# Self attention rows placed by TensorE instead of spilled and packed; rows of maxima and denominators issued by ScalarE

**Profile.** One profiled execution on the slowest core, in us unless ns is written; L12 is line 12 of the kernel. 1 busy time (PEld: TensorE's weight loads), 2 busy tenths in 40 slices (PEclk: granted clock), 3 DMA queues, 4 the chain that ended last, 5 costly groups with the idle time before them and its releaser, 6 DMA issues. The chain is left out here.

```text
span 955.7 us, 15668 instructions; the slowest of 8 cores (941.1 to 955.7 us)
## 1 busy us (share of the span) xinstructions
PE 766.2 (80%) x4595; PEld 376.2 (39%) x4595; DVE 460.3 (48%) x787; ACT 417.1 (44%) x892; POOL 165.3 (17%) x231
## 2 busy tenths in 40 slices
PE   5738688869999976876979878674569989996998
PEld 3413233212223343344636545561112222246898
DVE  2236576657860045563463464232978866004311
ACT  1503334647768822332525346021037868860121
POOL 3411013121302114220050140111010011002200
PEclk7856778879999997797999979885559999996999
DMA  6578612720100018300000000037940072307000
GB/s 138 130 137 124 103 28 68 110 59 27 54 8 10 14 28 248 117 3 4 4 4 1 4 3 1 6 50 135 120 65 4 2 192 68 138 1 195 5 1 13
DMA packets 64606, 57.80 MB, mean 60 GB/s; under 512 B 24497, under 2 KB 54830, under 8 KB 64526
## 3 DMA queue, kind: packets, MB, share of 16 engines
q1 hardware_dynamic: 63950, 56.67, 28.6%
q10 hardware_dynamic: 576, 0.13, 0.1%
HBM read 45.19 MB, written 8.41 MB: 56 GB/s over the span
## 5 line engine op out<-in xcount | busy, mean ns | idle before, releaser
L774 DVE TENSOR_REDUCE first_mx<-first_ps 128x2 f32<-128x1024 f32 (+4 forms) x136 | 144.2, 1096 | 69.2 <-PE first_ps L835 39.8
L749 ACT ACTIVATE first_prob<-first_ps 128x512 f32<-128x512 f32 (+4 forms) x272 | 136.7, 562 | 84.0 <-PE first_ps L861 43.5
L774 DVE TENSOR_REDUCE last_mx<-last_ps 128x2 f32<-128x1024 f32 (+1 forms) x104 | 117.2, 1180 | 33.7 <-PE last_ps L835 33.4
L749 ACT ACTIVATE last_prob<-last_ps 128x512 f32<-128x512 f32 (+1 forms) x208 | 112.0, 598 | 41.1 <-PE last_ps L858 40.2
L858 PE MATMUL last_ps<-last_late_qpack,last_late_kpack 112*128 112x512 bf16 (+1 forms) x208 | 67.8, 399 | 3.3 <-DMA last_late_qpack<-last_m_rows 2.7
L858 PE MATMUL first_ps<-first_cross_qpack,first_cross_kpack 112*128 112x512 bf16 (+1 forms) x208 | 67.4, 396 | 2.0 <-ACT first_prob L749 1.8
L835 PE MATMUL last_ps<-last_late_kpack,last_late_qpack 48*128 48x512 bf16 (+1 forms) x256 | 45.4, 410 | 22.0 <-DVE last_mx L774 19.5
L835 PE MATMUL first_ps<-first_cross_kpack,first_cross_qpack 48*128 48x512 bf16 (+1 forms) x256 | 39.8, 359 | 26.4 <-DVE first_mx L774 11.6
L873 PE MATMUL last_ps<-last_prob,all_late_vals 128*17 128x256 f32 (+3 forms) x560 | 59.9, 501 | 1.1 <-ACT last_sums L736 0.9
L873 PE MATMUL first_ps<-first_prob,first_cross_vals 128*17 128x512 f32 (+2 forms) x536 | 58.4, 509 | 0.2
L1733 PE MATMUL local_ps<-local_wqkv,local_hT 128*128 128x512 f32 x96 | 49.0, 653 | 9.4 <-DMA local_wqkv<-in_L_ffn_wqkv 5.0
(11 more groups left out here) (307 smaller groups left out, 1173.9 us busy)
## 6 DMA issues: line engine op xcount, KB each, us to landing
tail_w<-in_L_ffn_W SPq DMA_DIRECT2D x8, 1024.0 KB, 9.1
first_cross_kpack<-cross_kspill SPq DMA_DIRECT2D x24, 200.1 KB, 10.4
last_late_kpack<-late_kspill SPq DMA_DIRECT2D x24, 200.1 KB, 11.1
moe_w<-in_L_ffn_W SPq DMA_DIRECT2D x8, 512.0 KB, 7.9
local_w<-in_L_ffn_w SPq DMA_DIRECT2D x2, 1364.0 KB
late_kspill<-first_beside_parts SPq DMA_DIRECT2D x6, 300.8 KB, 3.1
first_rden<-first_den_spill SPq DMA_DIRECT2D x28, 64.0 KB, 2.1
first_self_qpack<-self_qspill SPq DMA_DIRECT2D x24, 64.0 KB, 2.4
```

The lines of the kernel that those rows point to most:

```text
L749: nc.scalar.activation(prob[0:rows, i % PROBS, q0:T], ps[0:rows, SCORE_BANK + i % S2_RING, q0:T], ACT.Exp, scale=SCALE).then_inc(exp_done, 1)
L774: nc.vector.tensor_reduce(out, src, AX_X, ALU.max).then_inc(jobs.taken["dve"], 1)
```

**Starting point.**

| what | value |
|---|---|
| time, median of 3 runs | 959.62 us (958.22 to 979.43) |
| the profiled execution's own time | 957.3 us |
| its span on the slowest core | 955.7 us |
| TensorE busy | 766.2 us (80%) |
| VectorE busy | 460.3 us (48%) |
| ScalarE busy | 417.1 us (44%) |
| GpSimd busy | 165.3 us (17%) |
| DMA packets, bytes | 64606, 57.80 MB |

**Reference program.**

```
x = x + y0, with y0 = (causal self attention of LN(x)  +  cross attention of LN(x) to ctx) @ Wp + bp   # first
x = x + local_ffn(LN(x))           # two layers of local attention and a gated MLP                     # local
x = x + cross attention of LN(x) to ctx, with its own weights                                          # last
x = x + top-2-of-8 experts of LN(x)                                                                    # moe

x: (4, 512, 256), ctx: (4, 1601, 128), 16 heads of 16; every attention is
q, k, v = heads(src @ W + b);  y = softmax(q k^T / sqrt(16) (+ causal mask)) v
```

**Patch.** For the self attention nothing is spilled or packed. Instead TensorE multiplies the three parts in SBUF (128 channels by 512 tokens each) with 0/1 matrices (`into_...`, 128 by 112 for each head), which puts each part's 16 channels of one head onto all their rows of the pack at once; three matmuls accumulate in a PSUM bank for one head. ScalarE copies the bank of queries into `qpack`; VectorE copies that of keys into `kpack` and adds a column that is 1 on the rows of ones. There are 32 such jobs (2 halves, 8 heads, queries and keys). GpSimd clears the six matrices and ScalarE fills them with 24 small copies of the identity. The ring of parts is 6 deep instead of 8.

The block of `prepare` no longer waits for spills; ScalarE waits for them at the beginning of `attend`, and a pack waits for the spills that it reads right before it is issued. For the first attention the cross attention's packs are all issued in `attend`. ScalarE, and no longer SyncE, issues the four DMAs of each group's rows of maxima and the four of its denominators, and it runs one tiny exponential at the start of each attention. These parts hold in the later attention as well, which keeps its spills and packs.

```diff
@@ -56,7 +56,7 @@
 PROBS = 11
 LEAD_SCORES = 3
 WEIGH_HALF = T // 2
-SPLIT_RING, PREP_RING = 4, 8
+SPLIT_RING, PREP_RING = 4, 6
 WARM_UP = 12
 TAIL_HALF = T // 2
 KEY_CHUNK = 401
@@ -167,6 +167,7 @@
 
     def __init__(self, nc, ph, name, causal, vals=None, kspill=None):
         self.name, self.causal, self.keys_stored = name, causal, kspill is not None
+        self.placed = causal
         self.nk = T if causal else TC
         self.ktiles = chunks(self.nk, P)
         self.KT = len(self.ktiles)
@@ -177,13 +178,13 @@
         self.rest = self.lchunks[self.whole:]
         assert len(self.rest) <= 1 and all(NT * n <= LOOK_CHUNK for _, n in self.rest)
         self.kvc = CT if causal else 1
-        self.qspill = nc.dram_tensor(f"{name}_qspill", [CT, P, 3, T], BF16).ap()
-        self.kspill = kspill if kspill is not None else spill_of_keys(nc, name, self.nk)
+        self.qspill = None if self.placed else nc.dram_tensor(f"{name}_qspill", [CT, P, 3, T], BF16).ap()
+        self.kspill = None if self.placed else kspill if kspill is not None else spill_of_keys(nc, name, self.nk)
         self.qpack = ph.sb(f"{name}_qpack", [P, H, T], BF16)
         self.kpack = ph.sb(f"{name}_kpack", [P, H, self.nk + self.nk % 2], BF16)
         self.vals = vals if vals is not None else ph.sb(f"{name}_vals", [P, self.KT, H, D + 1])
         self.packed = {(kind, c, rows): ph.sem(f"{name}_packed_{kind}{c}{rows}") for kind in "qk" for c in range(CT)
-                       for rows in (LEAD, REST)}
+                       for rows in (LEAD, REST) if not self.placed}
 
     def score_columns(self, qt, ch):
 
@@ -222,10 +223,9 @@
 class Splitter:
 
 
-    def __init__(self, nc, ph, sems, units, name, ring=SPLIT_RING):
-
-        self.nc, self.units, self.ring = nc, units, ring
-        widest = max(n for _, _, _, n, _ in units)
+    def __init__(self, nc, ph, sems, widest, name, ring=SPLIT_RING):
+
+        self.nc, self.units, self.ring, self.placed_by = nc, None, ring, {}
         self.parts = ph.sb(f"{name}_parts", [P, self.ring, 3, widest], BF16)
         self.rest = ph.sb(f"{name}_rest", [P, 2, widest])
         self.part_a, self.part_r, self.part_b, self.part_c = (sems.sem(f"{name}_part_{s}") for s in "arbc")
@@ -233,12 +233,17 @@
 
     def spilled_by(self, u):
 
-        return self.spilled[u % self.ring], 16 * (u // self.ring + 1)
+        return self.spilled[u % self.ring], 16 * sum(v not in self.placed_by for v in range(u % self.ring, u + 1, self.ring))
+
+    def all_spilled(self, engine):
+        for u in range(len(self.units)):
+            if u not in self.placed_by and u + self.ring >= len(self.units):
+                engine.wait_ge(*self.spilled_by(u))
 
     def first(self, act, u, bank):
         _, _, _, n, bias = self.units[u]
         if u >= self.ring:
-            act.wait_ge(*self.spilled_by(u - self.ring))
+            act.wait_ge(*(self.placed_by.get(u - self.ring) or self.spilled_by(u - self.ring)))
         self.nc.scalar.activation(self.parts[:, u % self.ring, 0, 0:n], bank[:, 0:n], ACT.Identity, bias=bias) \
             .then_inc(self.part_a, 1)
 
@@ -348,6 +353,7 @@
 
     with Phase(nc, f"{ph.name}_prep") as own:
         sb = own.sb
+        split = Splitter(nc, own, ph, max(T, KEY_CHUNK), "first", PREP_RING)
         xn, xnT = sb("xn", [P, NT, C]), sb("xnT", [P, CT, T])
         stats, mv = sb("stats", [P, NT, 6]), sb("mv", [P, NT, 2])
@@ -371,6 +377,13 @@
 
         order, units, unit_of = [], [], {}
 
+        heads = [hh for hh in range(H // CT)]
+
+        def add_placings(it, c):
+            for hh in heads:
+                for kind in "qk":
+                    order.append((("place", it.name, c, kind, hh), "act" if kind == "q" else "dve"))
+
         def add_unit(job, spill, c, at, n, bias):
             unit_of[job] = len(units)
             units.append((spill, c, at, n, bias))
@@ -393,6 +406,8 @@
         for it, _, fresh in attentions:
             if fresh:
                 order += [(("v", it.name, j), "act") for j in range((it.KT + 1) // 2)]
+            if it.placed:
+                add_placings(it, 0)
         if cross is not None:
             context, kv, kv_in, n_kv = cross
             weights[context.name].update(kv)
@@ -400,11 +415,22 @@
             order += [(("cT", j), "act") for j in range((context.KT + 3) // 4)]
             last_cT = order[-1][0]
             add_keys(context, 0, kv["bk"])
+            for it, _, _ in attentions:
+                if it.placed:
+                    add_placings(it, 1)
             for c in range(CT):
                 add_queries(context, c)
         in_order = [job for job, _ in order if job in unit_of]
         jobs = Jobs(ph, order, list(range(8)), ps, f"{ph.name}_prep")
-        split = Splitter(nc, own, ph, units, "first", min(len(units), PREP_RING))
+        split.units = units
+        split.placed_by = {unit_of[kind, it.name, c, *((0,) if kind == "k" else ())]: jobs.made_at(("place", it.name, c, kind, heads[-1]))
+                           for it, _, _ in attentions if it.placed for c in range(CT) for kind in "qk"}
+        setup["spilled"] = split.all_spilled
+        any_placed = any(it.placed for it, _, _ in attentions)
+        if any_placed:
+            into = {kind: [sb(f"into_{kind}{part}", [P, len(heads), ROWS], BF16) for part in "abc"] for kind in "qk"}
+            ones_at, blank, into_made = sb("ones_at", [P, 2]), ph.sem("blank"), ph.sem("into_made")
+            n_into = 2 * len(QPAIR) * 2
 
         with nc.Block(no_gpsimd_drain=True) as block:
             @block.sync
+                spilled = [job for job in in_order if unit_of[job] not in split.placed_by]
                 for it in keys_stored:
                     pack(sp, it, "k", 0, LEAD)
 
                 setup["ones"](sp)
                 last_unit = {}
-                for job in in_order:
+                for job in spilled:
                     last_unit[by_name[job[1]], job[0], job[2]] = unit_of[job]
                 tasks = list(last_unit)
-                now = [task for task in tasks if task[0] is attentions[0][0] and task[2] == 0]
-                at_once = max(last_unit[task] for task in now)
-                for u in range(len(units)):
-                    split.spill(sp, u)
-                    if u == min(at_once + 2, len(units) - 1):
-                        for v in range(max(0, at_once - split.ring + 1), at_once + 1):
-                            sp.wait_ge(*split.spilled_by(v))
-                        for it, kind, c in now:
-                            pack(sp, it, kind, c, LEAD)
-                for u in range(max(0, len(units) - split.ring), len(units)):
-                    sp.wait_ge(*split.spilled_by(u))
+                now = [task for task in tasks if task[2] == 0]
+                for job in spilled:
+                    split.spill(sp, unit_of[job])
+
+                def ready(engine, it, kind, c):
+                    for job in spilled:
+                        if job[:3] == (kind, it.name, c):
+                            engine.wait_ge(*split.spilled_by(unit_of[job]))
+
+                setup["ready"] = ready
+                if cross is None:
+                    for task in now:
+                        ready(sp, *task)
+                        pack(sp, *task, LEAD)
                 first = now + [(it, "k", 0) for it in keys_stored]
                 then = [task for task in [(it, "k", 1) for it in keys_stored] + tasks if task not in now]
-                setup["packs"] = [(*task, REST) for task in first] + [(*task, rows) for c in range(len(then)) for task in [then[c]]
-                                                                      for rows in (LEAD, REST)]
+                setup["packs"] = [(*task, LEAD) for task in first if cross is not None] + [(*task, REST) for task in first] \
+                    + [(*task, rows) for task in then for rows in (LEAD, REST)]
 
             @block.gpsimd
             def _(pool):
+                if any_placed:
+                    for part in range(3):
+                        for kind in "qk":
+                            nc.gpsimd.memset(into[kind][part][:].bitcast(F32), 0.0).then_inc(blank, 1)
                 rstd_of(nc, k, pool, mv, veps, rstd, ln_done, var_eps, rstd_done)
                 pool.wait_ge(rstd_done, 1)
                 setup["pool"](pool)
@@ -456,17 +490,50 @@
             @block.vector
             def _(dve):
                 normalize(nc, dve, rstd_done, lambda t: x_b[:, t, :], xn, stats, mv, rstd, ln_done, xn_done)
+                if any_placed:
+                    for odd in range(2):
+                        at = MAX_ROW[odd]
+                        nc.vector.tensor_reduce(ones_at[:, odd:odd + 1], k["ident"][:, at:at + D], AX_X, ALU.add).then_inc(into_made, 1)
+                    dve.wait_ge(into_made, n_into + 2)
                 for job, who in order:
                     if who != "dve":
                         continue
```

(93 more changed lines are left out.)

**Predicted.** It took the first attention's self packing to be bound by transfers, not an engine; terms -1 -12 -2 -2 +9 gave about 8 us won. Predicted: 951 us, 8 in 10 between 932 and 968.

**After the run.** The edit cost 4.7% of the run time.

The changed kernel took 1008.39 us (median of 4 runs), against 964.33 us for the kernel before beside it. The ratio is 1.0474, 95% interval 1.0401 to 1.0546: slower by 4.7%. The profiled execution took 1010.79 us, its span on the slowest core 1009.2 us. The prediction was 951 us, between 932 and 968.

The account below looks back on a forecast made before the run.

Parts of the forecast that it names:

- 0.4 us for each set of issues: ScalarE's new DMA issues, whole kernel: 22 sets of four charged 0.4 us each, 9 us lost.
- Issuing the maxima at once would bring the first exponential to 82 us: First attention's start: ScalarE issues the rows of maxima at once; first exponential at about 82 us, before 83.2; 1 us won.
- The looks would run on a warm clock: First attention's row-maxima matmuls: they begin some 6 us later than at 59.0, then run on a warm clock.
- 0.25 us a matmul: Preparation before the first attention: 96 matmuls of 512 bf16 columns replace self spills and packs, 24 us in all, partly hidden.
- the looks some 6 us later: Start of the first attention's block: the row-maxima matmuls begin some 6 us later than at 59.0.
- The gain in the self attention, put at 12 us: Self attention, 84 to 168 us: earlier cross packs, fewer bytes and a better clock give about 12 us.
- The cross attention, expected 2 us better: Start of the cross attention: 2 us more won.
- Loading the exponential's table ahead was put at 1 us in each attention: Start of each of the two attentions: exponential table loaded ahead, 1 us won in each.
- The sum: Whole kernel: -1 -12 -2 -2 +9, about 8 us won.
- The strongest way to the other side: Placings at 0.4 us a matmul delay everything 20 us; issue sets stop ScalarE, then TensorE, over 1 us each: about 981 us.

**Why the prediction was wrong.**

**The main cause.** The kernel became slower because ScalarE, which makes the exponentials that TensorE's scores wait for, now issues eight DMAs for each group of heads. With these issues given back to SyncE, and the first maxima sent ahead of the cross packs, the kernel took 956.71 us, 0.9993 of the kernel before (0.9976 to 1.0009); with SyncE issuing in its old order it took 965.01 us. The kernel before with nothing but these issues moved to ScalarE was slower by 4.7% (2.5 to 6.9%). By stages the changed kernel lost 48.7 us; about 42 go to these issues, some 6 to slow transfers of the first maxima.

**The failed step: 0.4 us for each set of issues.** The prediction read from the trace that four issues take 2.5 us on SyncE, and then charged 0.4 us a set on ScalarE, 9 us in all. It trusted that TensorE would cover the rest, without looking at what lets it run on. This is the last attention of the changed kernel, core 4:

```profile
769.87 0.59 ACT L808 ACTIVATE last_sums<-last_ps 128x512 f32<-128x512 f32 x1
770.53 2.46 ACTq L811 DMA_DIRECT2D last_den<-last_sums  x4
770.60 1.05 PE L951 MATMUL last_ps<-last_prob,all_late_vals 128*17 128x512 f32 x8
773.15 3.71 ACT L827 ACTIVATE last_prob<-last_ps 128x512 f32<-128x512 f32 x7 [2.70 <-issue]
773.89 0.38 PE L936 MATMUL last_ps<-last_late_qpack,last_late_kpack 112*128 112x512 bf16 x1 [2.24 <-ACT last_prob L827]
```

ScalarE stands still for 2.70 us. TensorE has three score banks; it fills them, makes the weighted values that are ready, and waits 2.24 us for an exponential to free a bank. In the kernel before the same spot has no gap, since SyncE issued beside:

```profile
748.75 0.59 ACT L736 ACTIVATE last_sums<-last_ps 128x512 f32<-128x512 f32 x1
749.23 1.58 ACT L749 ACTIVATE last_prob<-last_ps 128x512 f32<-128x512 f32 x3
749.42 2.45 SPq L623 DMA_DIRECT2D last_den<-last_sums  x4
749.49 1.05 PE L873 MATMUL last_ps<-last_prob,all_late_vals 128*17 128x512 f32 x8
750.48 0.39 PE L858 MATMUL last_ps<-last_late_qpack,last_late_kpack 112*128 112x512 bf16 x1
```

Six such sets fall among the last attention's exponentials, and it grew from 142.1 to 162.9 us: 20.8 / 6 = 3.5 us a set, nearly nine times the charge. Over all 22 sets it was 42 / 22 = 1.9 us a set. Windows over the whole stage show what the 20.8 us are made of (core 4, last attention; before, then changed; window, us, then PE, PEld, DVE, ACT, POOL busy, clock, DMA share, GB/s):

```profile
705.70:852.10 146.40, 139.29 (x987) 37.07 (x986) 76.71 (x73) 113.90 (x214) 14.01 (x22) 0.96 0.23 66
```

```profile
722.90:886.30 163.40, 145.52 (x987) 37.04 (x986) 76.77 (x73) 113.89 (x213) 12.36 (x21) 0.92 0.20 59
```

The same 987 matmuls are busy 6.2 us longer at the lower mean clock, and TensorE's idle time grows from 7.1 to 17.9 us. Over all cores the medians give 12.2 us more idle and 8.0 us more busy (137.5 to 145.5) at a clock of 0.92 in place of 0.97. In the kernel of 956.71 us the stage took 142.7 us. With two of each set's four issues put back on ScalarE it took 151.1 us, with all four of the denominators' sets alone 154.5 us, each in one run. So the cost is not in the rows of maxima alone, and it falls when ScalarE stops for less time; the maxima's sets alone were not run. That the pauses cause the lower clock is read from its going with them in every run, not from a run that held one of the two fixed.

**Issuing the maxima at once would bring the first exponential to 82 us.** It came at 92.3 us (81.8 before). The rows were issued at 78.4 us on core 2, not ahead of the 76.2 of before, since the looks began 6.4 us later. And the four transfers of 16 KB took 12.4 us to land (10.3 to 12.6 over the cores), since the cross packs, no longer behind the self packs, already filled the DMA engines; before, among the smaller self packs, they took 1.8 us. With the packs held until they had landed they took 1.8 us again, the first exponential came at 86.6 and the kernel took 998.19 us in place of 1008.39 (1.0444 and 1.0474 of the kernel before beside each). A queue of its own protected them little: from SyncE's queue, behind the same packs, they took 8.6 to 15.0 us. The Trainium skill, DMA: Bandwidth & Descriptors, "Issuing engines are not separate DMA queues", says that DMAs of all engines run on the same 16 DMA engines and that starting them elsewhere saves only the time it takes to initiate them. The trace agrees: packs from SyncE's queue slowed the rows in ScalarE's from 1.8 to 12.4 us. It adds that the time of initiating, 2.46 us for four, was here moved onto the engine that could least spare it.

**The looks would run on a warm clock.** The looks are the matmuls that give the row maxima, the first work of the attention's block. In the kernel of 956.71 us TensorE was at full clock (2.4 GHz) until 59.9 us and then stood still for 4.66 us at the change of blocks (core 3); all the looks behind ran at 0.50 (1.2 GHz). The block took 22.9 us to its first exponential against some 24 before, and the clock had no part in this 1 us: it was 0.50 before as well. The wait of 1.37 us that is told below, under what held, is of that size and is gone in this kernel. It is also why the median first exponential did not come before 86.6 us in any kernel with placings: the looks end there.

**What held.** The placings were put at 0.25 us a matmul, and the looks some 6 us later. The placing matmuls, of 512 columns, start 0.21 us apart, and the block began 6.4 us later. The Trainium skill, TensorE: Matmul & The Clock Gate, "Wait — 56ns, not 53.3ns?", gives 215.7 ns between starts of matmuls of 512 columns at full clock; the trace agrees. The gain in the self attention, put at 12 us, exists but is smaller: with the issues on SyncE it took 75.5 to 76.9 us against 82.6, at a median clock of 0.86 against 0.82. What part is clock and what part earlier packs no run separates. In the changed kernel the pauses of ScalarE ate it (87.3 us). The cross attention, expected 2 us better, lost 12.7. Loading the exponential's table ahead was put at 1 us in each attention. The trace bears this out: in the kernel before, the load stood ahead of the copy of the first maxima, and TensorE waited for that copy (core 2):

```profile
71.36 1.28 ACT L730 ACT_TABLE_LOAD   x1 [26.23 <-PE first_ps L901]
73.40 0.61 PE L835 MATMUL first_ps<-first_self_kpack,first_self_qpack 48*128 48x512 bf16 x2 [1.37 <-ACT first_m_rows L730]
```

In the changed kernel this wait is gone, and in the last attention the same wait fell from 1.59 to 0.31 us.

The sum again, as measured: the placing costs 5.2 us to the first exponential and gives back 5.7 in the self attention (the kernel of 956.71 us); contention for the first maxima costs some 6 us; the issues on ScalarE cost about 10 us in the self attention, 12 in the cross and 20 in the last. In the self attention of the kernel before they cost less, 4.7 us. The strongest way to the other side that the prediction named was half right: issues that stop TensorE for over 1 us were its second part, while its first, placings at 0.4 us a matmul, did not happen. Its time of about 981 us was still short of the 1008.39 measured, and it got little weight: slower by over 2% had a chance of 0.07.

**What to carry to other kernels.**

A DMA issue is an instruction of its engine: price a set at what the trace shows for it (0.6 us an issue here), and subtract only what the banks between that engine and the limiting one can hold. Where the limiting engine is TensorE, that is not all: of the 3.5 us a set in the last attention 2.0 were idle time and 1.3 matmuls that took longer at the lower clock seen with the pauses. Put issues on an engine with idle time, not on the one whose results free the limiting engine's buffers. When bulk transfers are removed from the front of a queue, ask which bulk transfers move up into their place, and let the small urgent transfer go first: here the order alone, with SyncE issuing, was the difference between 965.01 and 956.71 us.

**What the runs showed of the hardware.**

- Four issues took ScalarE 2.46 us and SyncE 2.45 us: the cost is the same on both queues. Sometimes it was longer (3.18 us on ScalarE for the next denominators of the last attention).
- Transfers of 16 KB on ScalarE's otherwise empty queue took 12.4 us to land while SyncE's queue kept the DMA engines full, 1.8 us without that. On SyncE's own queue, behind those packs, they took 8.6 to 15.0 us.
- A pause of 4.66 us without matmuls, behind a stretch of 28 us at 1.00 (core 3, 31.8 to 59.9 us), went ahead of 0.50 for the next 23 us, in which TensorE was busy 17.0 us.
- The load of ScalarE's table took 1.28 us, and where it stood ahead of the first copy of maxima, TensorE waited 1.37 us for that copy.
